# The output stage of an attention layer: where x, the inverse denominators and the attention sums are loaded from

## The edit

- The numerators' scratch array in DRAM gets another order, part before head, so that the 128 channels of a block lie at one stride; a chunk's part is then one load of 1 MB instead of four of 256 KB. Their buffers go from two to four, and waits count matmuls of the chunk four before.
- x is loaded by the attention stage, in four pieces of 2 MB between the units 2 to 5 of the last eight, into the place of `v_tok`, once the last head's values are copied out of it. `x1` is that place; ScalarE scales it in eight pieces of 2048 positions before the chunks.
- The inverse denominators are not written to DRAM. They lie in SBUF as 128 rows (16 heads times 8 chunks) of 512. VectorE splits them into a float32r high part and a rest. ScalarE makes 0/1 matrices from the identity, and TensorE multiplies by them, high part and rest, so that a PSUM bank holds each head's inverse over its 32 channels. VectorE multiplies with that bank, in four pieces of 512 per chunk.
- The products use four PSUM banks in place of eight, and the loops over chunks are unrolled.

```diff
--- before.py
+++ after.py
@@ -49,9 +49,8 @@
         self.den = nc.dram_tensor("scratch_den", (2, GROUPS, HPG, N), F32, kind="Internal").ap()
         self.rden = nc.dram_tensor("scratch_rden", (2 * GROUPS * HPG, N), F32, kind="Internal").ap()
 
-        self.att = nc.dram_tensor("scratch_att", (HEADS, 2, HD, N), F32, kind="Internal").ap()
+        self.att = nc.dram_tensor("scratch_att", (2, HEADS, HD, N), F32, kind="Internal").ap()
         self.att_den = nc.dram_tensor("scratch_att_den", (HEADS, 2, N), F32, kind="Internal").ap()
-        self.att_rden = nc.dram_tensor("scratch_att_rden", (HEADS, N), F32, kind="Internal").ap()
 
 
 def stage_qkv(nc, x, chan, wqT, wkT, wvT, bv, group_mean, scr, v_tok):
@@ -288,7 +287,7 @@
                         last.then_inc(mm_done, 1)
 
 
-def stage_attention(nc, scr, v_tok, ident_d):
+def stage_attention(nc, x, scr, v_tok, x1, x_in, ident_d):
 
 
 
@@ -435,7 +434,7 @@
                 sp.wait_ge(out_read, done(u + 1))
                 for half in (1, 0):
                     at = c * UNIT + half * BANK
-                    sp.dma_start(scr.att[head, :, :, at:at + BANK],
+                    sp.dma_start(scr.att[:, head, :, at:at + BANK],
                                  outn[half * 2 * HD:(half + 1) * 2 * HD, :]).then_inc(out_stored, 16)
                 sp.wait_ge(den_read, done(u + 1))
                 for half in (1, 0):
@@ -443,6 +442,12 @@
                     sp.dma_start(scr.att_den[head, :, at:at + BANK],
                                  outd[half * 2 * HD:(half + 1) * 2 * HD:HD, :]).then_inc(den_stored, 16)
 
+            def load_x(part):
+
+                sp.wait_ge(v_in, done(HEADS))
+                at = slice(part * UNIT, (part + 1) * UNIT)
+                sp.dma_start(x1[:, :, at], x.rearrange("(k p) n -> p k n", p=P)[:, :, at]).then_inc(x_in, 16)
+
             load_k(0, 0)
             load_q(0, 0, 0)
             load_q(0, 1, 1)
@@ -462,6 +467,8 @@
                         load_q(i * HEADS_PER_TURN + (place + 3) // UNITS, (place + 3) % UNITS, (place + 3) % QBUF)
                     if c == 0 and not (first and par == 0) and not (final and par == 1):
                         load_k(head + 1, 1 - par)
+                    if final and 2 <= place < 6:
+                        load_x(place - 2)
                     if not (final and place == TURN - 1):
                         load_shift(u + 1, (place + 1) % QBUF)
 
@@ -722,34 +729,47 @@
             turn(TURNS - 1, True)
 
 
-def stage_output(nc, x, chan_o, woT, scr, x1):
+def stage_output(nc, x1, x_in, chan_o, woT, ident_d, scr):
+
 
     R2 = 0.5 ** 0.5
+    RING = 4
+    WIDE = N // 2
     with ExitStack() as ctx:
         def sb(name, shape, dt=F32):
             return ctx.enter_context(nc.sbuf_tensor(name, shape, dt))
 
+        def pb(name):
+            return ctx.enter_context(nc.psum_tensor(name, [P, BANK], F32))
+
         def sem(name):
             return ctx.enter_context(nc.semaphore(name))
 
         w = sb("c_w", [P, KC, C])
         bo = sb("c_bo", [P, KC])
         bor = sb("c_bor", [P, KC])
-        att = sb("c_att", [P, 2, KC, BANK])
-        odd = sb("c_odd", [P, 2, KC, BANK])
-        rden = sb("c_rden", [P, 2, KC, BANK])
-        dens = sb("c_dens", [P, 3, HEADS * N // P])
-        ps = [ctx.enter_context(nc.psum_tensor(f"c_ps{i}", [P, BANK], F32)) for i in range(8)]
+        ident = sb("c_ident", [P, P])
+        att = sb("c_att", [P, RING, KC, BANK])
+        odd = sb("c_odd", [P, RING, KC, BANK])
+        dens = sb("c_dens", [P, 2, BANK])
+        inv = sb("c_inv", [P, BANK])
+        inv_hi = sb("c_inv_hi", [P, BANK], F32R)
+        inv_lo = sb("c_inv_lo", [P, BANK], F32R)
+        sel = sb("c_sel", [P, CHUNKS, HEADS, HD], F32R)
+        pinv = [pb(f"c_pinv{k}") for k in range(KC)]
+        pout = [pb(f"c_pout{t}") for t in range(KC)]
+
+        den_in = sem("c_den_in")
+        ident_in = sem("c_ident_in")
         w_in = sem("c_w_in")
-        x_in = sem("c_x_in")
-        att_in = [sem(f"c_att_in{i}") for i in range(2)]
-        rden_in = [sem(f"c_rden_in{i}") for i in range(2)]
-        den_in = sem("c_den_in")
-        den_sum = sem("c_den_sum")
-        inverted = sem("c_inverted")
-        inv_out = sem("c_inv_out")
+        att_in = [sem(f"c_att_in{r}") for r in range(RING)]
+        chain = sem("c_chain")
+        inv_ready = sem("c_inv_ready")
+        selected = sem("c_selected")
+        spread = sem("c_spread")
         joined = sem("c_joined")
         divided = sem("c_divided")
+        bor_ready = sem("c_bor_ready")
         scaled = sem("c_scaled")
         mm_done = sem("c_mm_done")
         added = sem("c_added")
@@ -757,101 +777,94 @@
 
         @block.sync
         def _(sp):
-            for s in (*att_in, *rden_in, mm_done, added, joined, divided):
-                sp.sem_inc(s, CREDIT)
             for s in range(2):
-                sp.dma_start(dens[:, s, :], scr.att_den[:, s, :].rearrange(
-                    "h (a n) -> h a n", n=HEADS * N // P)).then_inc(den_in, 16)
-            sp.dma_start(w[:], woT.rearrange("(k p) o -> p k o", p=P)).then_inc(w_in, 16)
-            sp.dma_start(bo[:], chan_o).then_inc(w_in, 16)
-            with sp.Fori(0, CHUNKS // 2) as i:
-                for b in range(2):
-
-                    sp.wait_ge(mm_done, done((i * 2 + b) * KC - KC))
-                    at = bass.ds((i * 2 + b) * BANK, BANK)
-                    if b == 1:
-
-                        sp.wait_ge(x_in, 16 * (i + 1))
-                    for k in range(KC):
-                        hs = slice(k * P // HD, (k + 1) * P // HD)
-                        sp.dma_start(att[:, b, k, :], scr.att[hs, 0, :, at]).then_inc(att_in[b], 16)
-                        sp.dma_start(odd[:, b, k, :], scr.att[hs, 1, :, at]).then_inc(att_in[b], 16)
-                    if b == 0:
-
-                        both = bass.ds(i * 2 * BANK, 2 * BANK)
-                        sp.dma_start(x1[:, :, both], x.rearrange("(k p) n -> p k n", p=P)[:, :, both]).then_inc(x_in, 16)
+                sp.dma_start(dens[:, s, :], scr.att_den[:, s, :].rearrange("h (a n) -> h a n", n=BANK)).then_inc(den_in, 16)
+            sp.dma_start(ident[:], ident_d).then_inc(ident_in, 16)
+            for n in range(CHUNKS):
+                r, at = n % RING, slice(n * BANK, (n + 1) * BANK)
+                if n >= RING:
+
+                    sp.wait_ge(mm_done, (n - RING + 1) * KC)
+                for s, dst in ((0, att), (1, odd)):
+                    sp.dma_start(dst[:, r, :, :], scr.att[s].rearrange("(k h) d n -> (h d) k n", k=KC)[
+                        :, :, at]).then_inc(att_in[r], 16)
+                if n == 0:
+                    sp.dma_start(w[:], woT.rearrange("(k p) o -> p k o", p=P)).then_inc(w_in, 16)
+                    sp.dma_start(bo[:], chan_o).then_inc(w_in, 16)
 
         @block.tensor
         def _(pe):
+            def lay_out(n):
+                pe.wait_ge(selected, n + 1)
+                for k in range(KC):
+                    if n:
+
+                        pe.wait_ge(divided, (n - 1) * KC + k + 1)
+                    lhs = sel[:, n, 4 * k:4 * (k + 1), :]
+                    pe.matmul(pinv[k][:], lhs, inv_hi[:], start=True, stop=False)
+                    pe.matmul(pinv[k][:], lhs, inv_lo[:], start=False, stop=True).then_inc(spread, 1)
+
+            pe.wait_ge(inv_ready, 1)
+            lay_out(0)
             pe.wait_ge(w_in, 32)
-            with pe.Fori(0, CHUNKS // 2) as i:
-                for b in range(2):
-                    n = i * 2 + b
-                    pe.wait_ge(divided, done(n + 1))
-                    for t in range(KC):
-
-                        pe.wait_ge(added, done(n * KC + t + 1 - 8))
-                        for k in range(KC):
-                            mm = pe.matmul(ps[b * KC + t][:], w[:, k, t * P:(t + 1) * P], att[:, b, k, :],
-                                           start=(k == 0), stop=(k == KC - 1))
-                        mm.then_inc(mm_done, 1)
+            for n in range(CHUNKS):
+                if n + 1 < CHUNKS:
+                    lay_out(n + 1)
+                for t in range(KC):
+                    if n:
+                        pe.wait_ge(added, (n - 1) * KC + t + 1)
+                    for k in range(KC):
+                        if t == 0:
+                            pe.wait_ge(divided, n * KC + k + 1)
+                        mm = pe.matmul(pout[t][:], w[:, k, t * P:(t + 1) * P], att[:, n % RING, k, :],
+                                       start=(k == 0), stop=(k == KC - 1))
+                    mm.then_inc(mm_done, 1)
 
         @block.scalar
         def _(act):
+            act.wait_ge(ident_in, 16)
+            rows = ident[:].rearrange("p (h n) -> p n h", n=CHUNKS)
+            for n in range(CHUNKS):
+                act.activation(sel[:, n, :, :], rows[:, n, :].unsqueeze(2).to_broadcast([P, HEADS, HD]),
+                               ACT.Copy).then_inc(selected, 1)
             act.wait_ge(w_in, 32)
```

(87 more changed lines are left out.)

## What the kernel has to compute

```python
attn = softmax(einsum('bhnd,bhmd->bhnm', q, k) * scale, axis=-1)
out = einsum('bhnm,bhmd->bhnd', attn, v)           # 16 heads, 32 channels each
out = out.transpose(0, 1, 3, 2).reshape(B, C, H, W)
out = conv1x1(out, wo, bo)                         # 512 x 512 matrix and a bias
x1 = (out + x) / sqrt(2)                           # input of layer 1
```

## The kernel as it stood

| | |
|---|---|
| median of 3 runs | 5617.67 us (5606.56 to 5618.09) |
| profiled execution | 5617.22 us, span 5615.4 us |
| TensorE busy | 5180.6 us (92% of the span) |
| VectorE busy | 4026.3 us (72%) |
| ScalarE busy | 2729.0 us (49%) |
| GpSimd busy | 3104.6 us (55%) |
| TensorE in the output stage | 129.9 us busy, 198.5 us idle before it |
| DRAM read, written | 139.39 MB, 80.48 MB |

### One profiled run, no edit

One profiled execution on the slowest core, in us unless ns is written; L12 is line 12 of the kernel. 1 busy time (PEld: TensorE's weight loads), 2 busy tenths in 40 slices (PEclk: granted clock), 3 DMA queues, 4 the chain that ended last, 5 costly groups with the idle time before them and its releaser, 6 DMA issues. The chain is left out here.

```text
span 5615.4 us, 98850 instructions
## 1 busy us (share of the span) xinstructions
PE 5180.6 (92%) x31784; PEld 2477.6 (44%) x31784; DVE 4026.3 (72%) x5231; ACT 2729.0 (49%) x5079; POOL 3104.6 (55%) x1336
## 2 busy tenths in 40 slices
PE   7989999999999999999999999999634899999977
PEld 3434444444444444444444444444212455555433
DVE  3238888888888888888888888888312677876633
ACT  1115666666666666666666666666400244344401
POOL 0006888888888888888888888888600000000000
PEclk9988999999999999999999999999867999999989
DMA  3230101011001010100010101000133000100164
GB/s 145 105 106 9 26 12 25 12 25 24 13 24 25 12 26 13 25 24 14 23 26 12 25 12 25 24 13 10 43 106 107 10 30 17 34 21 29 40 186 153
DMA packets 103213, 225.84 MB, mean 40 GB/s; under 512 B 14768, under 2 KB 23984, under 8 KB 99632
## 3 DMA queue, kind: packets, MB, share of 16 engines
q1 hardware_dynamic: 98464, 211.79, 12.5%
q10 hardware_dynamic: 4368, 8.65, 0.4%
HBM read 139.39 MB, written 80.48 MB: 39 GB/s over the span
## 5 line engine op out<-in xcount | busy, mean ns | idle before, releaser
L655 DVE TENSOR_REDUCE b_mx<-b_pmax 128x1 f32<-128x512 f32 x4096 | 2566.9, 682 | 535.1 <-PE b_pmax L511 532.4
L632 ACT ACTIVATE b_prob<-b_pscore 128x512 f32<-128x512 f32 x4096 | 2155.5, 602 | 1329.6 <-PE b_pscore L525 1324.5
L491 POOL TENSOR_TENSOR b_sums<-b_sums,b_prob 128x1024 f32<-128x1024 f32 x1024 | 2442.8, 2386 | 531.5 <-DVE b_sums L680 358.7
L511 PE MATMUL b_pmax<-b_kst,b_qst 96*128 96x512 f32 x4096 | 1773.2, 436 | 52.7 <-DVE b_mx L655 31.1
L525 PE MATMUL b_pscore<-b_qst,b_kst 98*128 98x512 f32 x4096 | 1658.4, 406 | 20.5 <-issue 12.8
L511 PEld LDWEIGHTS b_pmax<-b_kst,b_qst 96*128 96x128 f32 x4096 | 779.9, 190 | 1126.2 <-DVE b_mx L655 983.0
L538 PE MATMUL b_pout<-b_prob,b_vst 128*32 128x512 f32 x8192 | 1095.8, 607 | 0.0
L525 PEld LDWEIGHTS b_pscore<-b_qst,b_kst 98*128 98x128 f32 x4096 | 778.3, 190 | 396.3 <-issue 227.4
L485 POOL TENSOR_TENSOR b_sums<-b_prob 128x1024 f32<-128x1024 f32 x256 | 612.4, 2392 | 451.9 <-ACT b_prob L632 447.2
L1258 DVE SCALAR_TENSOR_TENSOR d_dsum<-d_ypad,d_dw,d_dsum 128x2048 f32<-128x2048 f32 x288 | 681.7, 2367 | 10.2
L1041 POOL TENSOR_TENSOR d_num_w<-d_vks,d_mask 128x128 f32<-128x128 f32 x8 | 5.6, 699 | 762.9 <-ACT d_vks L1219 762.9
(11 more groups left out here) (115 smaller groups left out, 2191.6 us busy)
## 6 DMA issues: line engine op xcount, KB each, us to landing
b_kst<-scratch_kh SPq DMA_DIRECT2D x32, 512.0 KB, 9.3
b_qst<-scratch_qh SPq DMA_DIRECT2D x128, 128.0 KB, 2.5
scratch_att<-b_outn SPq DMA_DIRECT2D x128, 128.0 KB, 2.3
scratch_num<-d_num SPq DMA_DIRECT2D x64, 256.0 KB, 2.0
f_num<-scratch_num SPq DMA_DIRECT2D x8, 2048.0 KB, 10.2
f_rden<-scratch_rden SPq DMA_DIRECT2D x64, 256.0 KB, 9.5
a_x<-in_x SPq DMA_DIRECT2D x4, 2048.0 KB, 14.7
scratch_qh<-a_high SPq DMA_DIRECT2D x8, 1024.0 KB, 4.0
```

The lines of the kernel that those rows point to most:

```text
L491: pool.tensor_tensor(acc, acc, p[:, step, :], ALU.add).then_inc(pool_added, 1)
L511: pe.matmul(pmax[max_bank(place_of(u, m))][:], qst[0:SUMS, b, t * P:(t + 1) * P], kst[0:SUMS, par, j * BANK:(j + 1) * BANK], start=True, s ...
L632: act.activation(prob[:, kt % PBUF, half * BANK:(half + 1) * BANK], pscore[score_bank(hs)][:], ACT.Exp, scale=SCALE).then_inc(exped, 1)
L655: dve.tensor_reduce(mx[:, t, j:j + 1], pmax[max_bank(place_of(u, m))][:], AX.X, ALU.max).then_inc(max_read, 1)
```

## A guess before measuring

The prediction took the output stage as bound by loads on SyncE's queue, TensorE waiting 198.5 us. Savings of 174 (waits) and 17 (matmuls), less 15 for laying out, gave 176; less 3, it predicted 5444 us, range 5428 to 5474.

## Timing with the edit

Faster: a run takes 3.3% less time than it did.

The changed kernel takes 5426.37 us (median of 4 runs, 5423.01 to 5429.77) against 5612.82 us before (median of 4 runs, 5606.56 to 5618.09; the 5617.67 us above is the median of three of them); the ratio is 0.9668, with a 95% interval of 0.9652 to 0.9685.

What follows compares the result with a forecast made beforehand.

Steps and rivals of the forecast that it cites:

- That the loads end last behind the waits of the kernel before: Output stage before the change: behind TensorE's 198.5 us of waiting for quotients, the loads are what ends last.
- That one SyncE queue at 53 GB/s was the limit: Output stage before: one 256 KB load of odd sums holds SyncE's queue 4.92 us, about 53 GB/s; four pairs per chunk.
- That 1 MB loads would fall below TensorE's own work: Output stage: 16 loads of 1 MB at 5.1 us each, 82 us in all, below TensorE's own work.
- That loads at 100 GB/s would still gain about 150 us: Output stage: if the 1 MB loads ran at only 100 GB/s, the change would still gain about 150 us.
- case of 53 GB/s: Strongest way to be slower: 1 MB loads stay at 53 GB/s, stage load-bound to about 4390, kernel 5643 us; slower 0.02.
- The matmuls of the chunks: Output stage: 129.9 us of matmuls become about 113, 17 saved, since the clock has no waits to fall in.
- The laying out: Output stage: 8 new f32r records per chunk at some 0.23 us each, 1.8 us per chunk, costing 15 us.
- The waits that remain: Output stage: of TensorE's 198.5 us of waiting about 24 remain, 174 saved; matmuls begin near 4060.
- The 3 us taken off for x in the attention stage and for VectorE's waits between chunks: 3 us off the gain, for x loads sharing the queue with shift and query loads, and VectorE's waits between chunks.

## Afterwards

### Why the forecast was right in direction and short in size

**Main cause.** The output stage was bound by four DMA engines out of sixteen. Numerators (the attention sums, not yet divided) and inverses were loaded in pieces of four heads by 32 rows, and such a load ran on a quarter of the engines: a DMA share of 0.26 at 99 GB/s in the stretches without the x load, and in one of them (34 us) exactly four transfers under way for 82% of the time and never fewer. 24 MB had to pass there, an estimated 254 us of the stage's 328 at that rate, and TensorE waited 198.5 us for them. With the rows of each load grouped as one head's 32 rows, and the order in DRAM, the bytes, the 256 KB and the count kept, the share rose to 0.97 to 1.07 and the kernel took 5480.3 us against 5614.5, 134 of the 186 us. With the numerators alone in loads of 128 rows at one stride it took 5489.5 us against 5615.0; with the change complete but the four-head loads put back it took 5487.4 us, 61 us slower, and its share was 0.26 again at 100 GB/s. The Trainium skill, page "DMA: Bandwidth & Descriptors", section "Why a DMA increments its semaphore by 16 and not by 1", says that the number of engines is the largest one up to 16 that divides the slowest dimension of both sides; four heads give 4, 32 or 128 rows give 16, and the traces agree (0.26 against 0.97 to 1.07).

**The other parts.** x moved alone into the attention stage brought 40 us (5575.2 against 5615.0); an estimated 21 of them are the quarter of x that had to pass the four engines. Spreading the inverses by a product with 0/1 matrices, in place of loading them, is worth 39 us in the changed kernel (5465.5 with the loads back); in the profiled executions 30 of the 32 us between the two are the start of the output matmuls. All the parts but the new form of the loads bring 128 us together (5487.4), and the form of the numerators' loads alone brings 125: each takes work off the same four engines, so their gains overlap and do not add up to 186. The ring of four gives nothing measurable (5430.0 with two buffers, 5426.4 with four).

**Point by point.** *That the loads end last behind the waits of the kernel before* was right. *That one SyncE queue at 53 GB/s was the limit* is the step with the wrong mechanism. It read a symptom: the 4.92 us for which a load of 256 KB held the queue. In the loop SyncE's numerators and ScalarE's inverses ran together at 99 GB/s, and it was the four engines that they shared.

*That 1 MB loads would fall below TensorE's own work* was right, but for another reason than size, as loads of 256 KB over 128 rows or over one head's 32 rows bring most of it too; and the step by which it was found was too careful: 205 GB/s came from one 2 MB load of the last stage, while the changed kernel's loads move 384 GB/s in the stretch from 4040 to 4060 us. *That loads at 100 GB/s would still gain about 150 us* is a slip in its own sum: 16 MB at 100 GB/s are 168 us from 4043 us on, to 4211, and with the 27 us that its case of 53 GB/s has behind the last load the stage ends at 4238, a gain of 127 us. With the four-head loads put back into the changed kernel, at 100 GB/s, the gain was 128 us.

*The matmuls of the chunks* were forecast as 113 us and take 13.33 us a chunk, 107.6 in all with the end of the last one: full clock from the first one, because the laying-out products ahead of them (the 0/1 products that spread the inverses) had brought it up. The granted clock was 0.50 from 4045.6 to 4050.7, where TensorE made these products, and 1.00 in the first 2.7 us of output matmuls; with the products left out and the inverses loaded, the first 3.5 us of output matmuls had 0.50. *The laying out* was forecast as 15 us and takes 19.9: 6.4 for the first two chunks, mostly at half clock, and 2.25 for each of the six others, seven steps of 0.23 as foreseen and 0.64 for the first record. A later chunk with its laying out takes 15.58 us, where 13.7 and 1.8 were foreseen. These two errors, 5 us each, cancel.

*The waits that remain* are the term that was mis-sized most: forecast 24 us, measured 13.6. The step that failed is the path at the stage's start. The forecast let TensorE wait for the first chunk's 3 MB, counted at 205 GB/s from about 4043, and start near 4060, and it added the laying out on top. The changed kernel's timeline shows another path:

```profile
4045.57 0.79 PE L804 MATMUL c_pinv<-c_inv_hi,c_sel 128*128 128x512 f32 x1 [13.26 <-DVE c_inv_lo L857]
4046.52 2.29 DVE L844 TENSOR_TENSOR c_att<-c_att,c_odd 128x2048 f32<-128x2048 f32 x1 [1.00 <-DMA c_odd<-scratch_att]
4049.68 0.79 PE L804 MATMUL c_pinv<-c_inv_hi,c_sel 128*128 128x512 f32 x1 [0.33 <-DMA c_bo<-in_bo]
4052.31 13.89 PE L819 MATMUL c_pout<-c_att,c_w 128*128 128x512 f32 x32
```

TensorE waits 13.3 us for the inverses (load, sum, reciprocal and split of the denominators), then makes the products of the first two chunks, and goes from them to the output matmuls without a gap. The numerators of the first chunk had landed at 4046.5, and of the 3 MB and the bias, issued from 4037.66 and all there at 4049.7, only the bias held TensorE up, for 0.3 us. So the output matmuls start 20.0 us after the attention's end and not 24, and 6.4 of these are laying out that the sum had counted a second time.

*The 3 us taken off for x in the attention stage and for VectorE's waits between chunks* were not lost: between the chunks TensorE waits for nothing, and the last group of the attention starts at 4027.5 to 4032.6 us in five kernels with x loaded there and at 4028.4 to 4034.8 in three without.

In sum, the stage's 328.4 us were to become 152 and became 141.1 (13.6 of waiting, 107.6 and 19.9 of work), 11 us more gain than forecast. With the 3 us, and an attention that ended 3.5 us earlier in one execution than in the other, less the 1 us that the stages behind took more, the profiled executions differ by 190 us where 173 were forecast. Part of the distance to the time itself is the kernel before: the forecast counted from 5617.7 us, and with one more run the median is 5612.8. The time lies only 1.6 us outside the range, less than such scatter; with the 10 us of the waits at the start right, the range would have held it.

**What stays open.** About a quarter of what x costs in the stage (the queue that runs dry behind x is an estimated 9 us, the quarter on the four engines 21, of 40); and why the loads of 32 rows are slower than those of 128 although all engines are busy.

### What to carry to other kernels

Read the DMA share beside the rate: a steady share of 0.26 at 99 GB/s while engines waited for data meant here that a quarter of the DMA engines did all the work, and then the first thing to change was the outermost dimension of the load (here 4 heads), before its size, the depth of the ring or the bytes. Lay scratch arrays out so that the rows of one load lie at one stride over all 128 partitions. When several parts of a change relieve the same limit, try each alone and each left out: here the form of the loads alone gave 125 us and all the rest without it 128, of 186. And when a stage is moved from loads to TensorE, count what can run inside the wait that is left at its start.

### What the runs showed that was not expected

The loads on four engines held 97 to 100 GB/s, 24 to 25 GB/s for each engine, over stretches of 34 to 200 us. The Trainium skill, page "DMA: Bandwidth & Descriptors", section "Specifications", gives about 27 GiB/s per engine, and the traces lie below that. Loads of 32 rows, on all 16 engines, moved 208 GB/s at a share of 1.07, so 13 GB/s per engine, where 1 MB loads of 128 rows moved 384 GB/s at a share of 1.04: in the DMA records a piece of 2 KB takes 168 ns in the first and 88 ns in the second. So a full share is no proof of a full rate. The Trainium skill, page "DMA: Bandwidth & Descriptors", section "Bandwidth", advises loads of 1 MiB or more; here 256 KB loads of 128 rows, many in flight, already moved 201 to 381 GB/s (with the weights' 1 MB among them), and with 1 MB loads the further gain can't be told from that of the other parts.
